# A graph network's products reordered into a software pipeline, a pivot chain interleaved with other work, and copies moved from GpSimd to ScalarE

## The diff under test

The tail behind the last step interleaves the seven pivots with the other small work, and starts them first; GpSimd counts its last rows later. VectorE compares ten of the 16 counts, in two instructions, and ScalarE six, by a sign with a bias, which TensorE adds with a weight of a half. ScalarE's sums of x stand half before and half behind that; its squares of the weights move from pass 1 to pass 0, and its variances from pass 0 to pass 1, with the factors taken at row 20. Both graph networks go in pairs of chunks through their products; b2 becomes a term that GpSimd adds to X, and ScalarE instead of VectorE moves W2's products out of PSUM. In the fourth LSTM stage ScalarE copies the three other time steps, one copy behind each of four tanh, and the last step's outputs are written in another order of elements.

```diff
-FACTORS_AT = 3
+FACTORS_AT = 20
...
-            count_rows(N // COUNT_ROWS - 2, 0)
-            count_rows(N // COUNT_ROWS - 2, 1)
...
+            count_rows(N // COUNT_ROWS - 2, 0)
+            count_rows(N // COUNT_ROWS - 2, 1)
...
-            gp.wait_ge(h_ready, PLAN[SKIPS]['units0'] + H_AHEAD)
-            for h in range(2):
-                for part in range(2):
-                    new = last_H[:, h * LSTM_HALF:(h + 1) * LSTM_HALF, part, :].rearrange("p b (w r) -> p b w r", r=SKIPS)
-                    old = Hv[:, :, h, part, :].rearrange("p (w r) b -> p b w r", r=SKIPS)
-                    pool.tensor_copy(new[:, :, :, 0:SKIPS - 1], old[:, :, :, 0:SKIPS - 1]).then_inc(early_states, 1)
+            gp.wait_ge(term_ready, 1)
+            for j in range(GROUP):
+                chunk = rows4(X[:, j * CW:(j + 1) * CW])
+                pool.tensor_tensor(chunk, chunk, b2_term[:, :].unsqueeze(1).to_broadcast([N, CB, N]), ALU.add).then_inc(x_biased, 1)
...
-            row_sums_of_x()
+            row_sums_of_x(0, NB // 2)
+            act.wait_ge(consts, 22)
+            act.wait_ge(grid_above_ready, 1)
+            for i in range(GRID - SIGNED, GRID):
+                A_.activation(grid_above[:, i * N:(i + 1) * N], col_index[:, :], ACT.Sign, bias=neg_counts[:, i:i + 1]).then_inc(grid_signed, 1)
+            row_sums_of_x(NB // 2, NB)
             shift_inner(0)
...
-            row_variances_of_x()
+            weight_squares()
             early_signs_of(0)
             shift_inner(1)
+            row_variances_of_x()
...
+            act.wait_ge(hidden_psum, 1)
+            A_.copy(b2_term[:, :], bank[7][:, 0:N]).then_inc(term_ready, 1)
+            def hidden_layer(j):
+                act.wait_ge(hidden_psum, j + 2)
+                A_.activation(slot_b[j], bank[j][:, :], ACT.Relu, bias=b1_col).then_inc(hidden_ready, 1)
+            def output_layer(j):
+                act.wait_ge(mlp_psum, j + 1)
+                A_.copy(slot_a[j], bank[4 + j][:, :]).then_inc(mlp_ready, 1)
+            hidden_layer(0)
+            hidden_layer(1)
+            output_layer(0)
+            hidden_layer(2)
+            output_layer(1)
+            hidden_layer(3)
+            output_layer(2)
+            output_layer(3)
...
+            normalise(0)
+            normalise(1)
+            mixed_rows(0)
+            act.wait_ge(ln_var_ready, 2)
+            ln_std(NB // 2, NB)
+            act.wait_ge(ln_scales, 6)
+            normalise(2)
+            mixed_rows(1)
...
+            def early_state(h, part):
+                act.wait_ge(h_ready, PLAN[SKIPS]['units0'] + H_AHEAD)
+                new = last_H[:, h * LSTM_HALF:(h + 1) * LSTM_HALF, part, :].rearrange("p b (w r) -> p w r b", r=SKIPS)
+                old = Hv[:, :, h, part, :].rearrange("p (w r) b -> p w r b", r=SKIPS)
+                A_.copy(new[:, :, 0:SKIPS - 1, :], old[:, :, 0:SKIPS - 1, :]).then_inc(early_states, 1)
             def lstm_round(z, it):
                 for s in range(z):
                     for a in range(2):
                         gates(z, it, a, s)
                         tanh_c(z, it, a, s)
+                        if z == SKIPS and s in (1, 2):
+                            early_state(s - 1, a)
...
-            for i in range(GRID):
-                pe.wait_ge(grid_above_ready, i // (GRID // 4) + 1)
-                last = mm(bank[2][:, 0:1], grid_above[:, i * N:(i + 1) * N], ones16[:, :], start=i == 0, stop=i == GRID - 1)
+            pe.wait_ge(warm_consts, 5)
+            mm(bank[2][:, 0:1], warm_weights[:, :], offset16, stop=False)
+            def add_compared(part):
+                compared = (GRID - SIGNED) // 2
+                pe.wait_ge(grid_above_ready, part + 2)
+                for i in range(part * compared, (part + 1) * compared):
+                    mm(bank[2][:, 0:1], grid_above[:, i * N:(i + 1) * N], ones16[:, :], start=False, stop=False)
+            def add_signed(first, end):
+                for i in range(first, end):
+                    pe.wait_ge(grid_signed, i + 1)
+                    at = (GRID - SIGNED + i) * N
+                    last = mm(bank[2][:, 0:1], grid_above[:, at:at + N], half16, start=False, stop=i == SIGNED - 1)
+                return last
+            add_compared(0)
+            add_signed(0, SIGNED - 2)
+            add_compared(1)
+            last = add_signed(SIGNED - 2, SIGNED)
...
+            mm(bank[7][:, 0:N], U_T[:, :], b2_row[:, :]).then_inc(hidden_psum, 1)
+            def hidden_product(j):
+                per_batch(bank[j], H[:, j * CW:(j + 1) * CW], U[:, :]).then_inc(hidden_psum, 1)
+            def output_product(j):
+                pe.wait_ge(hidden_ready, j + 1)
+                per_batch(bank[4 + j], slot_b[j], w2[:, :]).then_inc(mlp_psum, 1)
+            def back_product(j):
+                pe.wait_ge(mlp_ready, j + 1)
+                mm(bank[4 + j][:, :], U_T[:, :], slot_a[j]).then_inc(back_psum, 1)
+            hidden_product(0)
+            hidden_product(1)
+            output_product(0)
+            hidden_product(2)
+            output_product(1)
+            back_product(0)
+            back_product(1)
+            hidden_product(3)
+            output_product(2)
+            output_product(3)
+            back_product(2)
+            back_product(3)
+            keep_warm(*[CW] * 6, warm_bank=bank[3])
             pe.wait_ge(ln_scales, 4)
-            keep_warm(*[CW] * 6, warm_bank=bank[0])
...
+            keep_warm(*[CW] * 2, warm_bank=bank[3])
+            def mix_product(j):
+                pe.wait_ge(ln2_ready if j < GROUP - 1 else ln2_last_ready, j + 1 if j < GROUP - 1 else 1)
+                per_batch(bank[j], ln_slot[j], adj_T[:, :]).then_inc(z_psum, 1)
+            def graph_product(j):
+                pe.wait_ge(z_ready, j + 1)
+                mm(bank[4 + j][:, :], wg0[:, :], slot_a[j]).then_inc(g0_psum, 1)
+            def second_product(j):
+                pe.wait_ge(g0_ready, j + 1)
+                per_batch(bank[j], slot_b[j], wg1[:, :]).then_inc(g1_psum, 1)
+            def state_product(j):
+                pe.wait_ge(g1_ready, j + 1)
+                per_batch(bank[4 + j], slot_a[j], adj_T[:, :]).then_inc(mix_psum, 1)
+            mix_product(0)
+            mix_product(1)
+            graph_product(0)
+            graph_product(1)
+            mix_product(2)
+            mix_product(3)
+            second_product(0)
+            second_product(1)
+            graph_product(2)
+            graph_product(3)
+            state_product(0)
+            state_product(1)
+            second_product(2)
+            second_product(3)
+            state_product(2)
+            state_product(3)
...
             x_row = x_rows[STEPS % 2]
-            dve.wait_ge(row_copied, STEPS + 1)
+            FIRST, LAST = GRID_ROWS, N - 1
+            EARLY = LAST - 1 - (N - COUNT_ROWS)
+            dve.wait_ge(tail_shifted, 1)
+            tail_pivot(FIRST)
             dve.wait_ge(beta_ready, STEPS)
             D.tensor_scalar(signs[:, 1:STEPS + 1].bitcast(I32), betas[:, 0:STEPS].bitcast(I32), SIGN_BIT, ONE_BITS,
                             ALU.bitwise_and, ALU.bitwise_or).then_inc(tri_ready, 1)
+            tail_recip(FIRST)
+            dve.wait_ge(row_copied, STEPS + 1)
             D.tensor_scalar(betas[:, STEPS:STEPS + 1], x_row[:, N - 1:N], -1.0, None, ALU.mult).then_inc(tri_ready, 1)
-            then(D.reciprocal(inv_norm, x_row[:, N:N + 1]))
+            tail_pivot(FIRST + 1)
+            norm_done = ops(D.reciprocal(inv_norm, x_row[:, N:N + 1]))
+            tail_recip(FIRST + 1)
+            dve.wait_ge(tri_ready, 2)
+            square_done = ops(stt(scratch[:, STEPS:N - 1], betas[:, STEPS:N - 1], -1.0, betas[:, STEPS:N - 1], ALU.mult, ALU.mult))
+            tail_pivot(FIRST + 2)
             dve.wait_ge(sum_parts, 2 * STEPS + 1)
-            then(D.tensor_tensor(quads[:, STEPS:STEPS + 1], bank[1][:, N - 1:N], x_row[:, N - 1:N], ALU.mult))
...
+            quad_done = ops(D.tensor_tensor(quads[:, STEPS:STEPS + 1], bank[1][:, N - 1:N], x_row[:, N - 1:N], ALU.mult))
+            tail_recip(FIRST + 2)
+            after(square_done)
+            e2_done = ops(D.tensor_scalar(neg_e2[:, STEPS:N - 1], scratch[:, STEPS:N - 1], TINY, None, ALU.subtract))
+            tail_pivot(FIRST + 3)
+            after(quad_done)
+            diag_done = ops(D.tensor_tensor(d_row[:, LAST:N], quads[:, STEPS:STEPS + 1], inv_norm, ALU.mult))
+            tail_recip(FIRST + 3)
+            after(diag_done)
+            shift_done = ops(D.tensor_scalar(grid_pivots[:, LAST * GRID:], grid[:, :], -1.0, d_row[:, LAST:N], ALU.mult, ALU.add))
+            dve.wait_ge(tail_shifted, 2)
+            tail_pivot(FIRST + 4)
+            dve.wait_ge(rows_counted, 2 * (N // COUNT_ROWS - 1))
+            tail_recip(FIRST + 4)
+            flags_done = ops(stt(grid_flags[:, 0:EARLY * GRID], grid_pivots[:, (N - COUNT_ROWS) * GRID:(LAST - 1) * GRID], 0.0,
```

(168 more changed lines are left out.)

66 lines of the change are left out of this document (23 added, 43 removed).

## The program it belongs to

```python
def _L0_gnn_ref(features, A, W1, b1, W2, b2):
    deg = jnp.sum(A, axis=0) + jnp.sum(A, axis=1) - jnp.diagonal(A)
    d_inv_sqrt = jnp.where(deg > 0, jax.lax.rsqrt(deg), 0.0)
    L = jnp.diag(deg) - A
    L_norm = d_inv_sqrt[:, None] * L * d_inv_sqrt[None, :]
    _, U = jnp.linalg.eigh(L_norm)
    agg = jnp.einsum('mn,bnd->bmd', U.T, features)
    h = jax.nn.relu(agg @ W1 + b1)
    out = h @ W2 + b2
    return jnp.einsum('nm,bmd->bnd', U, out)

def _L1_gnn_ref(x, adj, Wg0, bg0, Wg1, bg1, Wih, Whh, bih, bhh):
    # _lstm_last: one LSTM layer over windows of p time steps, last hidden state
    h = jax.nn.relu(jnp.einsum('ts,bsh->bth', adj, x @ Wg0 + bg0))
    h = jax.nn.relu(jnp.einsum('ts,bsh->bth', adj, h @ Wg1 + bg1))
    Bv, Tv, Hd = h.shape
    for p in range(1, MAX_SKIP + 1):        # MAX_SKIP = 4
        nw = Tv // p
        wins = h[:, :nw * p, :].reshape(Bv * nw, p, Hd)
        last = _lstm_last(Wih[p - 1], Whh[p - 1], bih[p - 1], bhh[p - 1], wins)
        idx = jnp.arange(nw) * p + (p - 1)
        h = h.at[:, idx, :].set(last.reshape(Bv, nw, Hd))
    return h

h = jnp.maximum(_layernorm(x, axis=-1), 0.0)       # x is 128 x 128 x 128
x = x + _L0_gnn_ref(h, adj, W1, b1, W2, b2)
h = jnp.maximum(_layernorm(x, axis=-1), 0.0)
x = x + _L1_gnn_ref(h, adj, Wg0, bg0, Wg1, bg1, Wih, Whh, bih, bhh)
```

## Where the time went without the edit

| what | value |
|---|---|
| time, median of 3 runs | 534.62 us (534.5 to 535.12) |
| profiled execution, own time | 535.13 us |
| its span, slowest core | 533.4 us (cores 528.7 to 533.4) |
| busy: TensorE / VectorE / ScalarE / GpSimd | 83% / 87% / 69% / 35% of the span |
| granted clock, by core | 0.896 to 0.929 |
| Householder steps' last VectorE work, of this last step | starts at 276.26 us |
| VectorE sets the shifts of bisection pass 0, of pass 1 | starts at 286.13, 326.06 us |
| ScalarE's variances in pass 0 end | 318.4 us |
| first graph product; last state relu of the second network | starts at 416.08; ends at 449.58 us |
| second-layer normalisation ready, first to wait for | 434.73 us |
| tanh of the fourth LSTM stage's eight units start | 499.64, 506.12, 508.94, 512.64, 515.46, 518.28, 521.10, 524.31 us |

### Profiler output for the unedited kernel

One profiled execution on the slowest core, in us unless ns is written; L12 is line 12 of the kernel. 1 busy time (PEld: TensorE's weight loads), 2 busy tenths in 40 slices (PEclk: granted clock), 3 DMA queues, 4 the chain that ended last, 5 costly groups with the idle time before them and its releaser, 6 DMA issues.

```text
span 533.4 us, 10920 instructions; the slowest of 8 cores (528.7 to 533.4 us)
## 1 busy us (share of the span) xinstructions
PE 444.6 (83%) x2475; PEld 280.7 (53%) x2475; DVE 464.8 (87%) x2972; ACT 370.0 (69%) x1539; POOL 188.3 (35%) x746
## 2 busy tenths in 40 slices
PE   8999999999999999999974831626747999999794
PEld 3555555655666656666644621515314757446482
DVE  5999999999999999999999997996997584788875
ACT  3888888888888898888884268655801246777572
POOL 4246656655556556666673100000004000000400
PEclk9999999999999999999995555656879999999889
DMA  5500000000000000000000000000000000000002
GB/s 116 149 1 2 1 2 1 2 2 1 2 0 3 2 1 2 2 1 2 2 1 2 1 1 1 1 1 2 1 1 1 0 2 1 1 0 1 1 1 80
DMA packets 6105, 5.24 MB, mean 10 GB/s; under 512 B 244, under 2 KB 5016, under 8 KB 6040
## 3 DMA queue, kind: packets, MB, share of 16 engines
q1 hardware_dynamic: 6040, 4.54, 3.3%
HBM read 3.49 MB, written 1.05 MB: 9 GB/s over the span
## 4 chain that ended last, share of the span: by engine, by line
PE 52%; DVE 38%; ACT 6%; issue 3%; POOL 1%; DVEq 0%; POOLq 0%; ACTq 0%
PE bank L873 51%; DVE work L1202 14%; DVE step_cols L1202 3%; DVE work L1356 2%; DVE work L1433 1%; DVE work L1435 1%; DVE work L1492 1%; ACT normal_turned L690 1%; DVE grid_recip L1296 1%; ACT work L851 1%; ACT sign_scratch L714 1%; DVE work L1673 1%; DVE ident_x_odd L1202 1%; DVE work L1671 1%; DVE work L1490 1%
## 5 line engine op out<-in xcount | busy, mean ns | idle before, releaser
L873 PE MATMUL bank<-ones,warm_weights 128*128 128x512 f16 (+1 forms) x608 | 175.7, 379 | 9.5 <-DVE work L1202 7.0
L873 PE MATMUL bank<-work 128*128 128x1 f32 (+46 forms) x672 | 128.7, 294 | 6.2 <-ACT work L726 2.5
L873 PEld LDWEIGHTS bank<-work 128*128 128x128 f32 x672 | 97.9, 195 | 63.8 <-DVE work L1202 50.4
L1202 DVE SCALAR_TENSOR_TENSOR work<-work 128x10 f32<-128x10 f32 (+6 forms) x421 | 89.9, 251 | 11.0 <-ACT work L851 10.5
L873 PEld LDWEIGHTS bank<-ones,warm_weights 128*128 128x128 f16 x608 | 63.3, 122 | 24.5 <-DVE work L1202 8.2
L480 POOL TENSOR_TENSOR work<-work 128x1 f32<-128x1 f32 x126 | 23.9, 190 | 102.2 <-DVE work L1202 102.0
L657 ACT ACTIVATE step_cols<-below,work 128x1 f32<-128x1 f32 x126 | 37.1, 294 | 17.2 <-DVE work L1343 7.6
L662 ACT ACTIVATE step_cols<-bank,ident_tiny,step_cols 128x1 f32<-128x1 f32 x126 | 44.3, 351 | 0.1
L453 POOL TENSOR_SCALAR grid_next_part<-grid_recip,work 128x16 f32<-128x16 f32 x120 | 43.7, 365 | 0.2 <-DVE step_cols L1354 0.2
L668 ACT ACTIVATE normal_turned<-work 128x126 f32<-128x126 f32 (+62 forms) x126 | 42.4, 337 | 0.0
L485 POOL TENSOR_SCALAR late_cols<-work 128x1 f32<-128x1 f32 x126 | 35.6, 282 | 11.6 <-DVE step_cols L1354 3.3
(11 more groups left out here) (368 smaller groups left out, 1061.1 us busy)
## 6 DMA issues: line engine op xcount, KB each, us to landing
X<-in_x_dram SPq DMA_DIRECT2D x2, 512.0 KB, 8.6
out_dram<-X SPq DMA_DIRECT2D x4, 256.0 KB, 3.6
w<-in_L_gnn_W_dram SPq DMA_DIRECT2D x2, 64.0 KB
wg<-in_L_gnn_Wg_dram SPq DMA_DIRECT2D x2, 64.0 KB
adj_s<-in_adj_dram SPq DMA_DIRECT2D x1, 64.0 KB, 1.9
bias_rows<-in_L_gnn_b_dram SPq DMA_DIRECT2D x2, 0.5 KB
bias_rows<-in_L_gnn_bg_dram SPq DMA_DIRECT2D x2, 0.5 KB
bias_rows<-in_L_gnn_bih_dram SPq DMA_DIRECT2D x1, 8.0 KB
```

Of the source, the lines that this page charges most:

```text
L873: return T.matmul(dst, lhsT, rhs, start=kw.get("start", True), stop=kw.get("stop", True))
L1202: return D.scalar_tensor_tensor(dst, in0, scalar, in1, op0, op1)
```

## Measured

Change in run time: +1.2%.

The changed kernel took 540.87 us (median of 4 runs, 540.28 to 541.47) against 534.56 us for the kernel before (median of 4): the ratio is 1.0119, with a 95% interval of 1.0101 to 1.0138. It is slower by 6.3 us where 10.7 us less had been forecast.

A forecast was written before the change was run, and what follows sets the result against it. The prediction took one long chain, mostly through VectorE and TensorE, as the bound. Gains of 2.1 + 0.9 + 1.3 + 2.2 + 4.2 = 10.7 us gave 523.9 us, range 520.5 to 528.0.

The forecast's parts named there:

- moving them would save 4.2 us: Fourth LSTM stage: copies move from GpSimd to ScalarE; some 5.7 us given back, 1.5 us paid, 4.2 us net.
- The size of a copy: Fourth LSTM stage: each of ScalarE's four copies was to take about 0.85 us.
- The slack: Fourth LSTM stage: 0.6 us of slack in each unit against ScalarE's copies, which then cost 1.5 us together.
- What removing GpSimd's copy gives back: Fourth LSTM stage: VectorE's product takes 0.42 instead of 1.71 us without GpSimd's copy beside it; some 5.7 us back.
- The tail behind the last step: Behind the last step, up to the first shifts: 2.1 us less from the pivots and 0.9 us from the comparisons.
- The comparisons: Behind the last step: six of 16 go to ScalarE, the other ten take 10/16 of 3.0 us; 0.9 us less.
- The interleaved pivots: Behind the last step: thirteen dependent operations need 3.5 us and the rest hides between them; 2.1 us less.
- a lead of 4.3 us at the start of pass 1: Tail gains of 2.1 and 0.9 us, plus 1.3 us at pass 0's end from weight squares replacing variances before the signs.
- The graph networks: Both graph networks: pairs of chunks let two products run before the late normalisation; 2.2 us less over both.
- the contention that was feared: Graph networks: GpSimd's additions of b2 beside VectorE's work were to eat part of the 2.2 us gain.
- The lower clock: Slower case: with fewer warming matmuls TensorE's clock falls in the networks and stages behind, doubling 14 us of products.
- The prediction's case for a slower kernel: ScalarE becomes the chain in pass 0 and the fourth stage, and TensorE's clock falls; near 538 us, chance of slower 0.03.

## Review

### Why the prediction was wrong

**The main cause.** In the fourth LSTM stage ScalarE's four copies of the other time steps take 3.60 us each and stand on the chain of the stage: the units that hold one (a unit is one time step of one of the two streams) take 5.98 us instead of 2.82 us. With the copies back on GpSimd and everything else as changed the kernel took 532.37 us instead of 540.87 us; with only these copies put into the kernel before it took 543.56 us instead of 534.0 us. The prediction was that moving them would save 4.2 us; it cost 8.5 us. These 12.7 us are the largest part of the 17.0 us between the forecast of 523.9 us and the result.

**The size of a copy failed.** The prediction gave a copy of 768 elements 0.85 us, about what ScalarE's dense operations would suggest (256 elements took 0.42 us, 512 took 0.63 us), and doesn't speak of the order in which the elements are written. Here the inner index of the copy was the batch: 8 half-precision elements lie together in the source, but each goes 512 bytes behind the last in the target. With only the order of elements turned, so that time is inner and the target is nearly dense (the source then hops 64 bytes), the copy took 1.50 us and the kernel 533.89 us: 7.0 of the 8.5 us are the order. The Trainium skill says ("Advanced Engine Details and Errata", SBUF Cachelines) that SBUF is accessed in lines of 16 bytes, at full performance only if following accesses hit the same line. These runs agree: both orders are slower than dense rows suggest. The one with the hops of 512 bytes on the write side is slower by 2.4 times than the one with hops of 64 bytes on the read side.

**The slack failed.** The prediction set 0.6 us of idle ScalarE time in each unit against the copy. (By its own figures four copies then cost four times 0.25 us, 1.0 us; it wrote 1.5 us.) There was next to none to use. The unit is a ring: tanh on ScalarE, gates on ScalarE, product and sum on VectorE, next tanh; ScalarE is idle while VectorE finishes what the gates released. Before the change VectorE took the first gates' product 1.26 us after the gates began and didn't wait for them; with the copies it took it 1.19 us after they began and had waited 2.95 us. So the gates could come some 0.07 us later, by an estimate from these figures, and no more. A copy between tanh and gates shifts the gates and all behind them: a copy of 3.60 us lengthened the unit by 3.16 us (5.98 against 2.82), one of 1.50 us by 1.33 us.

**What removing GpSimd's copy gives back was right in kind, too large in size.** The prediction counted some 5.7 us, without a working; its own figures, a first gap between tanh of 6.5 us where later ones are 2.8, give 3.7 us. Measured are 4.45 us. VectorE operations that took 1.24 to 1.74 us beside it took 0.29 to 0.43 us without it, and the first gap between tanh fell from 6.48 to 2.03 us. The Trainium skill states ("SBUF — State Buffer", Who interferes with whom) that a VectorE instruction with two SBUF inputs contends with a GpSimd instruction that reads SBUF. The trace agrees: the product of two SBUF tiles took 1.71 us beside the copy and 0.42 us without. The scaling of one SBUF tile slowed as well, from 0.29 to 1.45 us. But these 4.45 us were only worth having if the work went somewhere off the ring.

**The last step's writes were left out of the sum.** Written 512 bytes apart they took 0.73 and 1.28 us instead of 0.45 and 0.73 us. With the copies still on ScalarE in the faster order, putting back the old order of these writes too brought the kernel from 533.89 to 532.68 us: 1.2 us.

**The tail behind the last step was nearly right.** Forecast were 3.0 us; the first shifts came 2.28 us earlier (283.85 against 286.13 us). The comparisons gave 1.05 us where 0.9 were forecast (six sixteenths of their 3.0 us would be 1.1). The interleaved pivots gave 1.23 us of 2.1: here the size of the chain failed. The prediction gave its 13 dependent operations 3.5 us, 0.54 us from pivot to pivot. The same 13 took 3.8 us before the change, and with other work between them the pivots stood 0.55 to 0.79 us apart and took 4.3 us from the start of the first to the end of the last. Two small operations follow before the comparisons can start.

**The bisection passes lost what they should have gained.** Forecast was a lead of 4.3 us at the start of pass 1, 1.3 us of it from pass 0; it was 2.0 us there and 0.6 us by the end of the refinements. The change gave each of the 40 signs a bias operand, a term that the prediction left out: 0.37 us each instead of 0.28 us. Without that operand the kernel took 538.1 us, 2.8 us less, and pass 0 took 38.4 us against 39.93 us before the change: the 1.3 us would have been there. The Trainium skill ("ScalarE: Activation LUTs", What ACT_TABLE_LOAD costs) has about 93 ns for every per-partition pointer operand of an activation; the trace's 0.09 us agrees. The other explanation, that the variances moved into pass 1 ate the lead, fell: without the operand, and with the variances where they are, VectorE's own count closes pass 1 again.

**The graph networks came out as forecast**: 33.91 to 31.34 us, 2.6 us less against 2.2. GpSimd's additions of b2 run from 416.38 to 421.35 us, all before VectorE's first residual sum at 421.55 us, so the contention that was feared isn't there. The lower clock that would have made the kernel slower didn't come there either: the granted clock was 1.00, TensorE's level of 2.4 GHz, over both networks with fewer warming matmuls. The prediction's case for a slower kernel (538 us) also named ScalarE becoming the chain in the fourth stage, and that half of it is what happened. But it put no price on that half and had its 14 us from the clock, so that its 538 us stand near the result by luck.

### What to carry to other kernels

Before a strided copy moves to another engine, write down the byte distance between following elements on both sides in the loop order that the copy will have; an operation's width alone gave 0.85 us for what took 3.60 us. Idle time of an engine inside a recurrence is not room for work: place work there only where the recurrence does not wait for that engine next. And look at operands as well as at operations in a diff: a bias of 1e-30 on 40 small activations cost 2.8 us, more than the 2.3 us that the reworked tail had gained. Most of the change was sound: with GpSimd's copies, the old order of the last writes and no bias it would take some 528.4 us, an estimate that takes 8.5, 1.2 and 2.8 us off 540.87 us; this kernel wasn't run.

### What the runs showed that was not expected

- ScalarE's copy of 768 half-precision elements takes 3.60 us when each is written 512 bytes behind the last and 1.50 us when the target is nearly dense and the source hops 64 bytes: 4.7 against 2.0 ns per element. GpSimd's four copies in the latter order took 6.47 us together, 1.6 us each, beside VectorE's work, so at that order ScalarE has hardly an advantage in speed.
- VectorE's writes of 256 half-precision elements cost 0.28 us more (one source) and 0.54 us more (two sources) with hops of 512 bytes in the target, although the source that was strided before is dense then.
- A per-partition bias costs 0.09 us per activation even at 52 elements, a third on top of 0.28 us.
- TensorE, left idle by the copies, slowed in one of the units: twelve matmuls took 2.42 us behind 2.56 us of idle time and the next twelve 2.24 us, against 1.47 us where the units were 2.8 us apart. The granted clock was 0.50 from 514 to 516 us, the level of 1.2 GHz. TensorE wasn't on the chain there. In the kernel before four of the eight cores saw such a fall too (0.65 to 0.67 over 505 to 513 us), behind the stretch in which GpSimd's copies held VectorE up, and there one unit took 3.7 us instead of 2.8 us.
